# A fused cross-attention and expert kernel: engine order per step rewritten, scores in two row tiles, value products in 64-column stationaries

### Which function is being tuned?

```python
# x, ctx: (128, 64, 128); 16 heads of 8 features; 8 experts, the top 2 per row; all float32
def attn(q, k, v, mask, wq, bq, wk, bk, wv, bv, wo, bo):
    qh = split_head(q @ wq.T + bq) * 8 ** -0.5
    kh, vh = split_head(k @ wk.T + bk), split_head(v @ wv.T + bv)
    scores = where(mask[:, None], -1e20, einsum('bhqd,bhkd->bhqk', qh, kh))
    o = einsum('bhqk,bhkd->bhqd', softmax(scores), vh)
    return merge_heads(o) @ wo.T + bo
def ffn(x, gate_w, w1, b1, w2, b2, w3, b3, sw1, sw2, sw3):
    scores = softmax(x @ gate_w.T)
    weights, idx = top_k(scores, 2)
    xs = x[:, None, :] * weights[:, :, None]
    y = 0
    for e in range(8):
        h = silu(xs @ w1[e].T + b1[e])
        y += sum(((h @ w2[e].T + b2[e]) * (xs @ w3[e].T + b3[e])) * (idx == e)[..., None], axis=1)
    return y + silu(x @ sw1.T) * (x @ sw2.T) @ sw3.T
x = x + tanh(g_xattn) * attn(layernorm(x), ctx, ctx, mask, ...)
x = x + tanh(g_ffn) * ffn(layernorm(x), ...)
```

### What does the change do?

Each engine's list per step is written as one flat sequence around six slots (`turn`, `up`, `down`), so that the slots begin at the head of the step. The exponentials of chunk s+1 and the first scores of s+2 are done at the end of step s. The output projection of chunk s moves from step s+1 to the end of step s, and the shared expert and its addition from the second to the first step behind it. The scores use two row tiles: 64 rows of the query and key features each, with one bank each, two `b` at a time, 128 columns per product instead of 256. The value products use stationaries of 64 columns, one per half of a head pair, in two bursts of four `b`; so both halves of the result hold wanted values, half as many transposes follow, and the output projection takes 16 products of a 64-column stationary instead of 4. ACT alone copies the transposed probabilities. The gathers take one chunk per step (steps 11 to 26) in pieces of two DMAs. The zeroing of the row bins is cut in four parts each and issued behind steps 0 to 3 instead of at the start and at step 1. The diff is cut: old lines that stand above are left out, and so are the new lists of ACT and DVE, which follow the same slots.

```diff
     for _c in range(_a, _b):
-        COMBINE_AT.setdefault(_s + (_c - _a) // 2, []).append(_c)
+        COMBINE_AT[_s + _c - _a] = _c
...
-            def gather(c, k):
+            def gather(c, k, h):
                 if k:
                     pool.wait_ge(s_gat[c], 16 * CT)
-                else:
+                elif not h:
...
                     pool.wait_ge(v_part, c + 1)
-                for i in range(CT):
...
             def step(s):
+                n, g, d, r, q = s, s + 3, s - 1, s - 2, SLOTS * s
+                c = COMBINE_AT.get(s)
+                if live(d):
+                    rstd2(d)
+                tile(q)
+                if c is not None:
+                    gather(c, 0, 0)
+                tile(q + 1)
+                if live(d):
+                    x2_low(d)
+                if c is not None:
+                    gather(c, 0, 1)
+                tile(q + 2)
+                if live(n):
+                    keep(n)
+                tile(q + 3)
+                if live(d):
+                    shared_low(d, 0)
+                if live(r):
+                    scatter(r, 0)
+                if live(g):
+                    rstd1(g)
+                tile(q + 4)
+                if live(d):
+                    shared_low(d, 1)
+                if c is not None:
+                    gather(c, 1, 0)
+                tile(q + 5)
+                if live(r):
+                    scatter(r, 1)
+                if c is not None:
+                    gather(c, 1, 1)
+                if s in (-1, 0, 1):
+                    weights_low(s + 1)
...
-            def zero_bins(k):
+            def zero_bins(k, i):
                 bins = xbin[k].rearrange("(p r) d -> p (r d)", p=P).rearrange("p (a n) -> p a n", n=512)
-                act.dma_start(bins, bc(zero[:, :], 1, (E + 1) * CAP * D // P // 512)).then_inc(s_zero[k], 16)
+                some = (E + 1) * CAP * D // P // 512 // ZERO_PARTS
+                act.dma_start(bins[:, some * i:some * i + some, :], bc(zero[:, :], 1, some)).then_inc(s_zero[k], 16)
...
             def probs_t(n, b):
                 act.wait_ge(p_pt, at(n, CB, b + 1))
+                if at(n, 2, b // BURST):
+                    act.wait_ge(p_pv, at(n, 2, b // BURST))
                 act.activation(prT[:, b % 4, :, :].rearrange("p g q -> p (g q)"), ps[:, PTB, :], ACT.Copy).then_inc(a_pt, 1)
...
+            def o_t(n):
+                act.wait_ge(p_ot, n + 1)
+                if n:
+                    act.wait_ge(p_ao, n)
+                o = ps[:, M1, :].rearrange("f (i j q) -> f i j q", j=J, q=S)
+                for j in range(J):
+                    last = act.activation(oT[:, :, j, :], o[:, :, j, :], ACT.Identity, bias=bv_s[:, j:j + 1])
+                last.then_inc(a_ot, 1)
...
+            def norm(n, i):
+                dve.wait_ge(p_pv, at(n, 2, i + 1))
+                o = ps[:, PVB, 0:BURST * OW].rearrange("q (a n) -> q a n", n=VW)
+                dve.reciprocal(rden[:, i, :], o[:, :, DH]).then_inc(v_rec, 1)
+                dve.wait_ge(v_rec, at(n, 2, i + 1))
                 if n:
+                    dve.wait_ge(p_ot, n)
+                dve.tensor_tensor(on[:, BURST * i:BURST * i + BURST, :].rearrange("q b (a d) -> q (b a) d", d=DH),
+                                  o[:, :, 0:DH], bc(rden[:, i, :], 2, DH), ALU.mult).then_inc(v_norm, 1)
...
-                for g in range(G):
-                    q = slice(32 * g, 32 * g + 32)
-                    last = dve.tensor_scalar(kexp[q, f % 2, g, :], ps[q, M0, :], bk_s[q, 0:1], None, ALU.add)
+                for g in range(2):
+                    last = dve.tensor_scalar(kexp[:, f % 2, g, :], ps[:, M0, :], bk_s[:, 0:1], half_s[:, g:g + 1],
+                                             ALU.add, ALU.mult)
...
+            def scores(m, u, r):
+                s4 = ps[:, SC1 if r else SC0, :].rearrange("q (a k) -> q a k", k=S)
+                dve.wait_ge(p_s, at(m, CB, 2 * u + r + 1))
+                dve.reduce_max(smax[:, r, :], s4, AX.X).then_inc(v_max, 1)
+                dve.wait_ge(v_max, at(m, CB, 2 * u + r + 1))
+                if m:
+                    dve.wait_ge(p_pt, at(m - 1, CB, 2 * u + 2))
+                part_of = pr[:, 2 * u:2 * u + 2, 2 * r:2 * r + 2, :].rearrange("q b g (p k) -> q b (g p) k", k=S)
+                dve.tensor_tensor(part_of, s4.rearrange("q (b a) k -> q b a k", b=2),
+                                  bc(smax[:, r, :].rearrange("q (b a) -> q b a", b=2), 3, S),
+                                  ALU.subtract).then_inc(v_sub, 1)
...
+            def pv(n, i):
+                pe.wait_ge(a_pt, at(n, CB, BURST * (i + 1)))
+                if not i:
                     pe.wait_ge(a_v, n + 1)
+                if at(n, 2, i):
+                    pe.wait_ge(v_norm, at(n, 2, i))
+                w = PR * VW
+                for one in range(BURST):
+                    for g in range(G):
+                        for j in range(J):
+                            col = OW * one + w * g
+                            last = pe.matmul(ps[S * j:S * j + S, PVB, col:col + w],
+                                             prT[:, one, g, S * j:S * j + S],
+                                             vexp[:, n % 3, BURST * i + one, g, w * j:w * j + w], start=True, stop=True)
                 last.then_inc(p_pv, 1)
...
+            def o_t(n):
+                pe.wait_ge(v_norm, at(n, 2, 2))
+                if n:
+                    pe.wait_ge(v_part, n)
+                for i in range(CT):
+                    last = pe.transpose(ps[:, M1, P * i:P * i + P],
+                                        on[:, 2 * i:2 * i + 2, :].rearrange("q b f -> q (b f)"), ident)
                 last.then_inc(p_ot, 1)
+            def attn_out(n):
+                pe.wait_ge(a_ot, n + 1)
                 for i in range(CT):
+                    for j in range(J):
+                        for half in range(2):
+                            last = pe.matmul(ps[S * half:S * half + S, M1, P * i:P * i + P], oT[:, i, j, :],
+                                             wo_s[:, half, j, :], start=(j == 0), stop=(j == J - 1))
                 last.then_inc(p_ao, 1)
...
+            def scores(m, u):
+                if not u:
                     pe.wait_ge(a_q, m + 1)
                     pe.wait_ge(v_k, m + 1)
                     pe.wait_ge(a_mneg, m + 1)
+                if at(m, CB, 2 * u):
+                    pe.wait_ge(v_sub, at(m, CB, 2 * u))
+                banks = (SC0, SC1)
+                for r, bank in enumerate(banks):
+                    pe.matmul(ps[:, bank, :].rearrange("q (b a k) -> q b a k", b=2, k=S), idupq_bf[S * r:S * r + S, :],
+                              bc(mkneg[S * r:S * r + S, m % 2, 2 * u:2 * u + 2, :], 2, PR * G // 2),
+                              start=True, stop=False)
+                for b in (2 * u, 2 * u + 1):
+                    for pair in range(PR):
+                        end = b % 2 == 1 and pair == PR - 1
+                        for r, bank in enumerate(banks):
+                            o = ps[:, bank, :].rearrange("q (b g p k) -> q b g p k", b=2, g=G // 2, p=PR)
+                            last = pe.matmul(o[:, b % 2, :, pair, :],
+                                             qexp[S * r:S * r + S, m % 2, b, 2 * pair:2 * pair + 2, :].rearrange(
+                                                 "f m q -> f (m q)"),
+                                             kexp[S * r:S * r + S, m % 2, :, S * b:S * b + S], start=False, stop=end)
+                            if end:
+                                last.then_inc(p_s, 1)
...
+            def up_down(q):
                 if q in TILE_AT:
                     tile_up(TILE_AT[q])
                 if q - 1 in TILE_AT:
                     tile_down(TILE_AT[q - 1], q)
...
             def step(s):
+                n, m, f, d, r, q = s, s + 1, s + 2, s - 1, s - 2, SLOTS * s
+                if live(n):
+                    probs_t(n, 0)
+                turn(q)
+                if live(n):
+                    probs_t(n, 1)
+                up_down(q)
+                turn(q + 1)
+                if live(n):
+                    probs_t(n, 2)
+                up_down(q + 1)
+                if live(n):
+                    probs_t(n, 3)
+                if live(m):
+                    scores(m, 1)
+                if live(d):
+                    x2_t(d)
+                turn(q + 2)
+                if live(n):
+                    pv(n, 0)
+                if live(d):
+                    gate(d)
+                up_down(q + 2)
+                if live(d):
+                    shared_first(d, 0)
+                if live(n):
+                    probs_t(n, 4)
+                turn(q + 3)
+                if live(r):
+                    rank(r)
+                if live(n):
+                    probs_t(n, 5)
+                if live(f):
+                    x_t(f)
+                if live(d):
```

(124 more changed lines are left out.)

368 lines of the change are left out of this document (129 added, 239 removed).

### What did one profiled run look like?

The page is one execution under the profiler, slowest core; times in us unless marked ns, Lnnn a source line. Parts: engine busy times, 40 slices in busy tenths (PEclk is TensorE's granted clock), DMA queues, the critical chain, the costliest instruction groups (busy, mean ns, idle before and its releaser), DMA issues.

```text
span 1372.9 us, 16680 instructions
## 1 busy us (share of the span) xinstructions
PE 910.8 (66%) x4940; PEld 753.1 (55%) x4940; DVE 608.8 (44%) x1705; ACT 528.2 (38%) x1080; POOL 529.0 (39%) x495
## 2 busy tenths in 40 slices
PE   2677877768676778687777667687866845566700
PEld 1466756546465757575656556475755734444500
DVE  3566645648544536365634444375633223211100
ACT  1344243343344453444433433445344434333300
POOL 3112133132231311313133827414156683278276
PEclk9889678888887777878786977878776566555555
DMA  9356010010221221312121424312123354466423
GB/s 325 112 193 216 0 40 16 25 32 8 66 70 55 76 80 59 95 50 78 59 85 40 113 73 91 104 58 66 59 76 90 97 115 117 125 143 161 139 42 53
DMA packets 115672, 120.28 MB, mean 88 GB/s; under 512 B 12160, under 2 KB 83968, under 8 KB 115584
## 3 DMA queue, kind: packets, MB, share of 16 engines
q1 hardware_dynamic: 82944, 83.09, 19.9%
q0 software_dynamic: 22528, 16.79, 7.0%
q10 hardware_dynamic: 10112, 19.33, 3.8%
HBM read 72.49 MB, written 46.68 MB: 87 GB/s over the span
## 4 chain that ended last, share of the span: by engine, by line
PE 34%; POOL 22%; issue 20%; DVE 13%; ACT 7%; DMA 2%; SPq 1%; POOLq 0%; ACTq 0%; DVEq 0%
POOL part L478 11%; PE ps L1124 6%; POOL xbin L465 6%; PE ps L1037 4%; PE ps L1065 4%; PE ps L1039 3%; PE ps L1038 3%; PE ps L1051 3%; POOL hl L487 2%; DVE smax L944 2%; PE ps L1121 2%; DVE kexp L860 1%; DVE bn L780 1%; PE ps L1109 1%; PE ps L1190 1%
## 5 line engine op out<-in xcount | busy, mean ns | idle before, releaser
L478 POOL DMA_INDIRECT part<-ybin,idy x128 | 198.3, 1549 | 41.3 <-issue 33.0
L1124 PE MATMUL ps<-kexp,qexp 128*128 128x256 f32 x512 | 181.7, 492 | 0.0
L465 POOL DMA_INDIRECT xbin<-xs,idx x128 | 125.8, 983 | 137.6 <-DVE idx L902 103.9
L1065 PEld LDWEIGHTS ps<-vexp,prT 128*128 128x128 f32 x1024 | 163.1, 240 | 5.8 <-ACT prT L562 2.4
L1065 PE MATMUL ps<-vexp,prT 128*128 128x36 f32 x1024 | 159.2, 310 | 2.4 <-DVE on L820 1.6
L1051 PE MATMUL ps<-cst,pr 128*128 128x128 f32 x512 | 104.2, 341 | 70.6 <-ACT pr L556 70.6
L562 ACT ACTIVATE prT<-ps 128x512 f32<-128x512 f32 x96 | 57.4, 598 | 231.7 <-PE ps L1051 231.7
L944 DVE TENSOR_REDUCE smax<-ps 128x8 f32<-128x512 f32 x128 | 88.1, 688 | 128.8 <-PE ps L1124 128.6
L1124 PEld LDWEIGHTS ps<-kexp,qexp 128*128 128x128 f32 x512 | 131.3, 256 | 23.6 <-issue 1.6
L973 DVE SCALAR_TENSOR_TENSOR prod<-ps,wt,x 128x256 f32<-128x256 f32 x92 | 44.5, 484 | 213.3 <-PE ps L1039 213.2
L487 POOL TENSOR_TENSOR hl<-hb,hh 128x256 fp32r<-128x256 f32 x92 | 75.6, 837 | 164.0 <-ACT hh L667 163.5
(11 more groups left out here) (150 smaller groups left out, 2076.6 us busy)
## 6 DMA issues: line engine op xcount, KB each, us to landing
wt<-wtab SPq DMA_DIRECT2D x92, 386.0 KB, 3.1
xbin<-zero ACTq DMA_DIRECT2D x2, 9216.0 KB, 30.7
xr<-xbin SPq DMA_DIRECT2D x92, 128.0 KB, 2.2
ybin<-yr SPq DMA_DIRECT2D x92, 128.0 KB, 1.9
xin<-in_x SPq DMA_DIRECT2D x16, 256.0 KB, 2.9
cT<-in_ctxT SPq DMA_DIRECT2D x16, 256.0 KB, 3.5
part<-in_x SPq DMA_DIRECT2D x16, 256.0 KB, 2.9
out<-part SPq DMA_DIRECT2D x16, 256.0 KB, 3.2
```

Of the source, the lines that this page charges most:

```text
L465: pool.indirect_dma_start(out=xbin[GROUP_OF[r] % 2], out_offset=bass.IndirectOffsetOnAxis(ap=idx[:, r, k, i:i + 1], axis=0), in_=xs[:, k, ...
L478: pool.indirect_dma_start(out=part[:, c % PARTS, i, :], out_offset=None, in_=ybin[GROUP_OF[c]], in_offset=bass.IndirectOffsetOnAxis(ap=idy ...
L1065: last = pe.matmul(ps[:, PVB, 256 * (b % 2) + w * g:256 * (b % 2) + w * g + w], prT[:, b % 4, g, :], vexp[:, n % 3, b, g, :], start=True, ...
L1124: last = pe.matmul(ps[:, bank, :].rearrange("q (g p k) -> q g p k", g=G, p=PR)[:, :, pair, :], qexp[:, m % 2, b, 2 * pair:2 * pair + 2, :] ...
```

### What were the times without the change?

| what | before |
|---|---|
| time, median of 3 runs | 1381.9 us (1379.22 to 1388.02) |
| time of the profiled execution | 1374.71 us |
| its span | 1372.9 us |
| PE busy | 910.8 us (66%) |
| PE weight load busy | 753.1 us (55%) |
| DVE busy | 608.8 us (44%) |
| ACT busy | 528.2 us (38%) |
| POOL busy | 529.0 us (39%) |
| granted PE clock, mean | 0.751 |

### What did the forecast say?

The prediction took TensorE to bound the chunk stretch, though not at its peak (busy 69 to 73 us of every 100). It summed 1381.9 - 195 + 8 + 25 = 1220 us, between 1130 and 1320.

### Faster or slower?

Run time went down by 21.1%.

| what | before | after |
|---|---|---|
| time, median | 1380.56 us (4 runs) | 1088.75 us (4 runs, 1085.25 to 1094.81) |
| ratio to before, 95% interval | | 0.7886 (0.7837 to 0.7935) |
| profiled execution: its time; its span | 1374.71 us; 1372.9 us | 1094.81 us; 1093.0 us |
| PE busy; rest of the span | 910.8 us; 462.1 us | 719.8 us; 373.2 us |
| PE weight load busy | 753.1 us | 578.7 us |

The kernel is 292 us faster. In both kernels VectorE adds the residual once per step, so these additions cut the trace into steps. The 15 steps between the first and the last take 701.9 us instead of 986.5, 284.6 us less. The stretch ahead of them is 24.3 us shorter, that behind them 29.0 us longer; these two are rougher, since the addition has moved from the middle of a step to its head.

What follows compares the result with a forecast made beforehand.

Steps and rivals of the forecast that it cites:

- both mechanisms: In the chunk steps, the change was to shorten TensorE's busy time and its idle time, some 20 of about 72 us.
- the sum: Savings over the steps: about 14 us in each of 11 with tiles, some 7 in each of 6 before, 195 us.
- Products, 5 us per step less for the scores and 3 for the values: TensorE's score and value products, with row tiles and column halves side by side: 5 and 3 us less per step.
- The waits, 4.9 us per step for the exponentials and 3.8, half of 7.6, for the low part of h: TensorE's waits per step: 4.9 us on the exponentials should go, 7.6 us on the low part of h should halve.
- 25 us taken back by the new chain at a step's end: At a step's end, value products, normalisation, transpose and projection in a chain take back, say, 25 us of the gain.
- 8 us lost at the end: Behind the last tile, each chunk's second gather half waits for its first, about 2 us four times: 8 us lost.
- The reason given for the wait on the exponentials: TensorE's wait on the exponentials, 4.9 us per step, should go because they are done a step ahead.
- The reason given for the low part of h: This wait, 7.6 us per step, should halve: the scatter, waiting for its indices, no longer stands ahead in GpSimd's list.
- The way to a slower kernel: Smaller products don't overlap, adding 8 us per step; the step's end stalls engines 6 more: about 1420 us; slower 0.10.

### Why was the prediction wrong?

The forecast was 1220 us, 1130 to 1320; the kernel takes 1088.75. The direction was right, and both mechanisms acted. The step that failed is the sum: it took 195 us for the steps where its own terms make 261, it had no term for TensorE's granted clock, which rose, and it gave 25 us back for a delay that did not come.

The main cause of the gain is that TensorE's small products run side by side in the two halves of the array. With the same products issued one half after the other, and all else of the new kernel kept, the time was 1248.89 us instead of 1088.75: 160 of the 292 us. Undone alone, the score products cost 62 us and the value products 99. The shorter bursts, by their length at the high clock level, make an estimated 96 of the 160 us; the rest goes with the granted clock, which was 0.94 in steps without tiles and 0.89 in steps with tiles, and 0.73 and 0.82 when the halves took turns. The second cause is the rest of the change, with the new order of the engines' lists: with the halves taking turns the kernel was still 132 us faster than before, and since TensorE's busy time was then that of before (915.3 against 910.8 us), those 132 us are closed gaps.

Point by point:

- *Products, 5 us per step less for the scores and 3 for the values.* About right at the old clock. TensorE's busy time fell by 14.7 us per step with tiles (55.2 to 40.5) and by 11.5 without (40.0 to 28.5), but the granted clock rose too, from 0.78 to 0.89 and from 0.84 to 0.94. With the new kernel's busy time stretched to the old clock (40.5 x 0.89 / 0.78 is 46.2, and likewise without tiles), an estimate, 9.0 and 8.1 us are left for the products, and 5.7 and 3.4 are the clock's. The prediction had no term for the clock; over 11 and 6 steps these make some 83 us. That the order of the products moves the clock is shown by the run with the halves in turn; why it does is open.
- *The waits, 4.9 us per step for the exponentials and 3.8, half of 7.6, for the low part of h (what rounding leaves over of a tile's hidden values, which the down product needs).* TensorE's gaps fell by 8.5 us per step with tiles (19.5 to 11.0), against 8.7, and by 6.7 in steps without. That this agrees is in part luck. Of the 73.9 us that were read as the wait for the low part of h, 30.3 were put down to it, 28.5 to issue and 15.1 to another input; the reason given for the exponentials was wrong (below); and TensorE's waits for the tiles' rows and for their product grew over the run from 19.0 to 62.5 and from 20.2 to 55.2 us.
- *The sum, 14 us in each of 11 steps and 7 in each of 6, 195 us.* This is the step that failed. The terms named ahead of it add up to 16.7 us with tiles (5 + 3 + 4.9 + 3.8) and to 12.9 without (5 + 3 + 4.9); over 11 and 6 steps that is 261 us. The sum took off a quarter with no row behind it. Measured were 23.2 us in four steps with tiles (74.7 to 51.5) and 18.1 us in three without (56.5 to 38.4), and 284.6 us over the 15 steps between the first and the last residual addition. (Over all five steps without tiles and all ten with them it was 14.9 and 21.0 us a step.) The terms' own 261 us, with nothing else changed, would have given 1154 us.
- *25 us taken back by the new chain at a step's end.* It did not come. TensorE waits 21.2 us in all there for the copies of the attention result, where the old kernel waited 39.2 us for its copies (29.9 ahead of the transposes, 9.3 ahead of the projection): the chain was moved, not added.
- *8 us lost at the end.* Too small, it was 22.5: from the last tile to the end it is 90.6 us instead of 68.1, since besides the waits for each chunk's first half the twelfth chunk is now gathered there too, as a fifth beside the last four. With two chunks per step put back the end took 68.2 us, but the last tile was done 28.3 us later (1030.7 against 1002.4), and the time was 1097.49 us. On balance the spread over single steps pays 9 us at most, close to the scatter of the runs.
- *The reason given for the wait on the exponentials, that they are done a step ahead.* Wrong. With the exponentials put back, in the new kernel, at the head of the step that uses them, the time stayed at 1090.33 us. What had made TensorE wait 70.6 us before is seen in the old kernel's chain of waits at a step's edge (start us, us, what):

```profile
501.87 1.08 PE ps L1109 x32
...
505.00 0.51 ACT vexp L595
505.52 0.60 ACT vexp L595
506.14 1.28 ACT L611
...
507.57 1.05 ACT pr L556
508.67 0.47 PE ps L1051
```

  ACT comes to the first exponential (`pr`) only behind its copies of the new values (`vexp`) and the table load of the router's exponential (L611, 1.28 us), and those copies need PE's value projection (L1109), nearly the last products of its step. So TensorE runs dry. In the new list TensorE has scores and the output projection left behind that projection. This is read from the trace and was not tried by itself in the old kernel.
- *The reason given for the low part of h, that the scatter stood ahead of it.* Right, and shown from both sides. The scatter sends a chunk's rows to their experts, and GpSimd does it and the low parts in one list. GpSimd's timeline in the old kernel (idle time in brackets):

```profile
472.24 1.03 POOL L465 DMA_INDIRECT xbin<-xs,idx  x1 [10.14 <-DVE idx L902]
...
477.08 0.73 POOL L487 TENSOR_TENSOR hl<-hb,hh 128x256 fp32r<-128x256 f32 x1
```

  The low part of h (`hl`) comes behind a scatter that waited 10.14 us for its indices. Moving the scatters behind the low parts in the old kernel, and nothing else, brought it from 1377.81 to 1331.86 us; TensorE's wait for the low part of h fell from 65.0 to 19.4 us, and its wait for another low part behind the scatters, that of the rows of router and shared expert, from 19.3 to nothing. Moving the first scatter ahead again in the new kernel brought it from 1088.75 to 1203.3.
- *The way to a slower kernel, products that don't overlap, 1420 us.* With the halves in turn it took 1248.89 us. The doubled number of products did not cost 8 us per step, as was assumed: TensorE's busy time was 4.5 us above that of before in the whole run.

What stays open: why the order of the products moves the clock, and how the 132 us divide. The scatters' place was worth 46 us taken from the old kernel and 115 (one scatter) taken from the new; the other waits and the smaller items of the change were not tried by themselves.

### What carries over to other kernels?

If a product fills only half of the array's rows or columns, give neighbours in TensorE's list different halves: here the loop order alone was worth 160 us, with the same instructions, in part by the clock. In an engine's list, an instruction whose input comes late belongs behind those that a critical engine waits for; moving two scatters was worth 46 us in the old kernel, and misplacing one cost 115 in the new. And when the terms of a sum are read from rows, keep what they add up to, and look at the granted clock of the stretch as a term of its own.

### What did the runs show of the hardware?

Two halves of the array side by side made the value bursts of 64 products 1.80 times as fast (3.70 us to 2.05) and bursts of masks and scores 1.52 times (1.95 to 1.28). The Trainium skill gives up to 2 for two tiles ("TensorEngine Tiling (Array Packing)", section "Theoretical Speedup"); the runs lie below that.

The order of the products changed the granted clock. With the halves in turn, instead of side by side, it was 0.73 instead of 0.94 in steps without tiles and 0.82 instead of 0.89 in steps with tiles. TensorE's busy share does not order these clocks: in steps without tiles it was 71% at 0.84 in the old kernel, 74% at 0.94 in the new one and 86% at 0.73 with the halves in turn, and a lower clock by itself makes products longer and the share larger: the burst of 64 value products that took 2.05 us at the high level took 3.61 in the low stretch shown here. With the score products alone in turn, the steps without tiles show a long stretch at 1.2 GHz; the windows of one at the high level and of the low one behind it (window, its us, busy us and instructions of PE, PEld, DVE, ACT, POOL, then granted clock, DMA share, GB/s):

```profile
187.90:201.50 13.60, 10.64 (x170) 8.82 (x169) 6.12 (x20) 7.55 (x12) 1.84 (x3) 1.00 0.80 284
201.50:225.40 23.90, 22.36 (x147) 18.84 (x146) 12.55 (x45) 7.51 (x14) 6.06 (x6) 0.50 0.21 78
```

The new kernel, in steps of the same kind:

```profile
185.40:219.60 34.20, 25.12 (x333) 19.41 (x332) 22.65 (x69) 22.16 (x38) 15.26 (x16) 1.00 0.50 180
219.60:223.00 3.40, 2.91 (x22) 2.76 (x20) 1.17 (x7) 1.19 (x2) 0.08 (x1) 0.51 0.00 0
```

With the halves of the scores in turn the clock stayed at the low level for 23.9 us in which PE was busy 22.36 us; with the halves side by side it was low for 3.4 us, behind 34.2 us at the high level with PE busy 25.12. By the Trainium skill ("TensorE: Matmul & The Clock Gate", "Part 1: The HAM clock gate") the clock is low by default and activity releases it. By that alone the clock should have risen in the 23.9 us, which were busy for 94%; the row shows that it did not, and why was not found.
